# Graph layer and mixture of experts on one core: own rows loaded transposed, hidden bias by ScalarE, third and later items at the period's end

**Profiler page.** One profiled execution on the slowest core, in us unless ns is written; L12 is line 12 of the kernel. 1 busy time (PEld: TensorE's weight loads), 2 busy tenths in 40 slices (PEclk: granted clock), 3 DMA queues, 4 the chain that ended last, 5 costly groups with the idle time before them and its releaser, 6 DMA issues.

```text
span 1313.3 us, 28551 instructions
## 1 busy us (share of the span) xinstructions
PE 1208.3 (92%) x6699; PEld 1009.3 (77%) x6700; DVE 949.9 (72%) x3417; ACT 598.2 (46%) x1294; POOL 349.4 (27%) x336
## 2 busy tenths in 40 slices
PE   3299999999999999999999999999999999887557
PEld 2178888888888888888888888888888888776445
DVE  9777777777777777777777777777777777666433
ACT  2354444444444444444444444445555554545421
POOL 7532112211221122112211222122322222333420
PEclk9999999999999999999999999999999999887759
DMA  4323222222232223222222222222222222221100
GB/s 131 91 72 95 73 76 69 93 73 74 69 92 72 76 69 93 72 75 69 93 74 74 69 93 69 78 69 77 78 84 70 69 77 70 79 75 50 44 29 25
DMA packets 73015, 97.75 MB, mean 74 GB/s; under 512 B 29463, under 2 KB 39654, under 8 KB 72880
## 3 DMA queue, kind: packets, MB, share of 16 engines
q1 hardware_dynamic: 58120, 50.80, 14.0%
q0 software_dynamic: 14176, 45.64, 11.2%
q10 hardware_dynamic: 584, 0.07, 0.0%
HBM read 75.95 MB, written 20.60 MB: 74 GB/s over the span
## 4 chain that ended last, share of the span: by engine, by line
PE 87%; DVE 5%; ACT 3%; issue 2%; POOL 1%; DMA 1%; POOLq 0%; ACTq 0%; DVEq 0%; SPq 0%
PE h_ps L744 18%; PE z_ps L664 11%; PE z_ps L662 11%; PE z_ps L663 11%; PE t_ps L685 8%; PE y_ps L663 5%; PE y_ps L664 5%; PE y_ps L662 5%; PE r_ps L738 5%; PE m_ps L674 4%; PE h_ps L755 2%; PE y_ps L717 1%; ACT msg_hi L563 1%; DVE in_node L793 1%; POOL msg_lo L477 1%
## 5 line engine op out<-in xcount | busy, mean ns | idle before, releaser
L477 POOL TENSOR_TENSOR msg_lo<-msg,msg_hi 128x512 f16<-128x512 f32 x116 | 134.5, 1161 | 828.8 <-ACT msg_hi L563 828.6
L447 POOL DMA_INDIRECT in_node<-in_x,edge x158 | 159.2, 1008 | 40.4 <-issue 33.7
L662 PE MATMUL z_ps<-wg_hi,xt_hi 128*128 128x512 f32 x316 | 132.0, 418 | 0.2 <-issue 0.2
L867 DVE BATCH_NORM_STATS2 stat_e<-in_node 128x6 f32<-128x512 f32 x174 | 111.9, 683 | 23.3 <-DMA in_node<-in_x,edge_further 15.5
L664 PE MATMUL z_ps<-wg_hi,mt_lo 128*128 128x512 f32 x316 | 125.6, 398 | 0.0
L664 PE MATMUL z_ps<-wg_hi,xt_lo 128*128 128x512 f32 x316 | 125.4, 397 | 0.0
L663 PE MATMUL z_ps<-wg_lo,xt_hi 128*128 128x512 f32 x316 | 125.4, 397 | 0.0
L662 PE MATMUL z_ps<-wg_hi,mt_hi 128*128 128x512 f32 x316 | 124.8, 395 | 0.5 <-issue 0.5
L663 PE MATMUL y_ps<-w_lo,ht_hi 128*128 128x512 f32 x316 | 125.1, 396 | 0.0
L664 PE MATMUL y_ps<-w_hi,ht_lo 128*128 128x512 f32 x316 | 125.0, 396 | 0.0
L663 PE MATMUL z_ps<-wg_lo,mt_hi 128*128 128x512 f32 x316 | 124.7, 395 | 0.0
(11 more groups left out here) (158 smaller groups left out, 2875.8 us busy)
## 6 DMA issues: line engine op xcount, KB each, us to landing
x_in<-in_x SPq DMA_DIRECT2D x78, 256.0 KB, 2.6
out<-o_sb SPq DMA_DIRECT2D x78, 256.0 KB, 2.0
rdeg<-deg_rows SPq DMA_DIRECT2D x79, 64.5 KB, 2.9
in_node<-in_x,edge POOLq DMA_INDIRECT x158, 3.9
w_stage<-in_w_gnn SPq DMA_DIRECT2D x2, 1024.0 KB, 8.1
w_stage<-in_w SPq DMA_DIRECT2D x2, 1024.0 KB, 5.1
edge<-edge_list SPq DMA_DIRECT2D x79, 2.0 KB, 1.8
in_node<-in_x,edge_further POOLq DMA_INDIRECT x16, 3.5
```

The costliest lines, as they stand in the source:

```text
L447: pool.indirect_dma_start(out=raw[:, slot, a, :], out_offset=None, in_=x[:, :], in_offset=bass.IndirectOffsetOnAxis(ap=edges[:, a, 0:1], a ...
L477: pool.tensor_tensor(msg_lo[:, a, :], msg[:, a, :], msg_hi[:, a, :], op=ALU.subtract).then_inc(s_mlo, 1)
L662: nc.tensor.matmul(bank[:, :], hi[:, c, :], w_hi[:, w_from + c, :], start=start and c == 0, stop=False)
L867: dve.bn_stats(stat_e[:, a, :], raw[:, slot, a, :]).then_inc(s_es, 1)
```

**Old kernel.**

- time before, median of 3 runs: 1316.65 us (1314.07 to 1317.25)
- profiled execution: own time, span: 1314.92 us, 1313.3 us
- busy: TensorE, VectorE, ScalarE, GpSimd: 92%, 72%, 46%, 27%
- mean granted TensorE clock: 0.968
- a period in mid-run (router of one tile to router of the next, 600.55 to 615.14): 14.59 us
- TensorE's waits for `msg_lo` (GpSimd), in total: 47.3 us, 16 waits
- TensorE's first transposes of own rows begin at: 56.03 us
- items summed in all (79 first ones): 116
- trips (VectorE statistics: 174 of 512 elements are two for each of 87 rounds, 79 of them first rounds): 8, in the last five tiles

**Task.**

```python
m = layernorm(x)                                   # per row, no weights
mean = segment_sum(m[src], dst, N) / maximum(degree, 1)[:, None]
x = x + relu(concat([m, mean], -1) @ w.T)          # w: 512 x 1024
f = layernorm(x)
probs = softmax(f @ Wr + br)                       # 8 experts, the top 2 kept
h_e = relu(f @ W1[e] + b1[e])                      # 64 wide per expert, 8 x 64 = 512
x = x + sum_e gate_e * (h_e @ W2[e] + b2[e])
```

**Modification.**

- The host also passes x transposed. The own rows' columns are loaded by DMA into `xt_in` (four buffers) and split in two from there; normalising, transposing and the wait for `xn` are gone. The norm is put elsewhere: in the setup the own half of the GNN weights has its mean over the input features taken away (four fp32 matmuls with ones, four VectorE passes), and ScalarE multiplies the finished own product in PSUM by each row's factor before the product of the means is added.
- The hidden bank starts as a ScalarE copy of the bias rows; the matmul that wrote them is gone, with its preparation.
- The last quarter of the output product comes after the transposes of the normalised rows.
- The trips have statistics, scales, one-hot rows and counts of their own and stand at the end of the period on each engine: on TensorE behind the hidden product, on VectorE behind the routing, on ScalarE behind the softmax exponential, on GpSimd behind the gather for tile u+4.

The core of the diff ("..." where hunks or lines are left out):

```diff
@@ -358,6 +375,12 @@
                 n = rows_of(k, c)
                 sync.dma_start(x_in[0:n, c % 4, :], x[bass.ds(node_tile(k, c) * P, n), :]).then_inc(s_x[c % 4], 16)
 
+            def load_xt(k, c):
+                n = rows_of(k, c)
+                sync.dma_start(xt_in[:, c % 4, :, 0:n],
+                               xt[:, bass.ds(node_tile(k, c) * P, n)].rearrange("(a p) n -> p a n", p=P)
+                               ).then_inc(s_xt[c % 4], 16)
...
@@ -392,6 +417,8 @@
                     if cur:
                         wait_apart(sync, (s_x1, u + 1))
                         load_x(k, c + 4)
+                        wait_apart(sync, (s_xtlo, u + 1))
+                        load_xt(k, c + 4)
                 if prev:
                     n = rows_of(k, c - 1)
...
@@ -589,9 +626,14 @@
                     act.activation(ht_hi[:, :, :], t13_ps[:, :].rearrange("p (c n) -> p c n", c=KC), ACT.Copy).then_inc(s_hthi, 1)
                     act.wait_ge(s_gt, u)
                     act.activation(gt_rows[0:3 * X, :], r_ps[0:3 * X, 256:256 + P], ACT.Copy).then_inc(s_gtc, 1)
+                if cur:
+                    if isinstance(k, int) and c == 0:
+                        act.wait_ge(s_opened, 1)
+                    at_least(act, s_hg, u)
+                    act.activation(h_ps[:, :], b1_b[:, :], ACT.Copy).then_inc(s_biased, 1)
                 if nx2:
                     with act.If(items > 1):
-                        second_item(act, v, c + 2, further, lambda n: second(n, c % 2))
+                        second_item(act, v, c + 2, further, lambda n: second(n, c % 2, (c + 2) % 4))
                 if cur:
                     act.wait_ge(s_n2, NORM2_STEPS * u + 2)
                     act.activation(ln_v2[:, :], mv2[:, 1:2], ACT.Ln, bias=eps_col[:, 0:1]).then_inc(s_ln2, 1)
@@ -601,38 +643,36 @@
                     at_least(act, s_x2t, u)
                     act.activation(xn2[:, :], x1[:, c % 2, :], ACT.Identity, bias=shift2[:, 0:1],
                                    scale=rstd2[:, 0:1]).then_inc(s_xn2, 1)
-                if nx2:
-                    more_trips(act, v, items, further, (trips,), (trips,), trip(v, 2), lambda j, n: trip(v, 3)(n))
                 if cur:
                     act.wait_ge(s_x2t, u + 1)
                     at_least(act, s_h, u)
                     act.activation(x2t_hi[:, :, :], t2_ps[:, :].rearrange("p (c n) -> p c n", c=KC), ACT.Copy).then_inc(s_x2hi, 1)
+                if nx1:
+                    act.wait_ge(s_zk, u + 2)
+                    act.activation(z_ps[(c + 1) % 2][:, :], z_ps[(c + 1) % 2][:, :], ACT.Copy,
+                                   scale=scale[:, (c + 1) % 4, 0:1]).then_inc(s_zs, 1)
                 if nx2:
-                    act.wait_ge(s_xt, v + 1)
-
-                    act.activation(xt_hi[:, :, :], t13_ps[:, :].rearrange("p (c n) -> p c n", c=KC), ACT.Copy).then_inc(s_xthi, 1)
+                    act.wait_ge(s_xt[(c + 2) % 4], 16 * (uses(k, c + 2, 4) + 1))
+                    act.activation(xt_hi[:, :, :], xt_in[:, (c + 2) % 4, :, :], ACT.Copy).then_inc(s_xthi, 1)
                 if nx3:
-                    n = items_to(act, further, w)
-                    t = items_to(act, trips, w)
-                    guess_rstd(t, slice(0, LANES), w)
+                    guess_rstd(w, slice(0, LANES), w)
+                if cur:
+                    act.wait_ge(s_rt, ROUTE_STEPS * u + 2)
+                    act.activation(ex[:, :], lg[:, :], ACT.Exp, bias=neg_max[:, 0:1],
+                                   accum_out=ex_sum[:, 0:1]).then_inc(s_exp, 1)
                 if nx2:
+                    more_trips(act, v, items, further, (trips,), (trips,), trip(2), lambda j, n: trip(3)(n))
                     act.wait_ge(s_sum, act.snap(further) + (v + 1))
                     at_least(act, s_z, u + 1)
                     act.activation(mt_hi[:, c % 2, :, :], m_ps[:, :].rearrange("p (c n) -> p c n", c=KC), ACT.Copy,
                                    scale=1.0 / MSG_SCALE).then_inc(s_mthi, 1)
-                if cur:
-                    act.wait_ge(s_rt, ROUTE_STEPS * u + 2)
-                    act.activation(ex[:, :], lg[:, :], ACT.Exp, bias=neg_max[:, 0:1],
-                                   accum_out=ex_sum[:, 0:1]).then_inc(s_exp, 1)
                 if nx3:
-                    act.wait_ge(s_es, t * EDGE_STEPS + EDGE_STEPS)
-                    at_least(act, s_xt, w)
-                    act.activation(xn[:, :], x_in[:, (c + 3) % 4, :], ACT.Identity, bias=shift[:, 0:1],
-                                   scale=scale[:, 0:1]).then_inc(s_xn, 1)
-                    item_rows(n, (c + 3) % 2, 0, True)
-                    item_hi(n, (c + 3) % 2, 0, True)
-
-            act.wait_ge(s_small, 16 * 7)
+                    n = items_to(act, further, w)
+                    act.wait_ge(s_es, w * EDGE_STEPS + EDGE_STEPS)
+                    item_rows(n, (c + 3) % 2, 0, True, shift[:, (c + 3) % 4, 1:LANES], scale[:, (c + 3) % 4, 1:LANES])
...
@@ -645,6 +685,15 @@
                 for b, (c0, c1) in enumerate(blocks):
                     if c == c0:
                         pe.wait_ge(s_block, 2 * b + 2)
+                    if b == 0 and c == c1:
+                        pe.wait_ge(s_wg[0], 16)
+                        pe.wait_ge(s_const, 11)
+                        for a in range(KC):
+                            last = nc.tensor.matmul(z_ps[0][:, :], ones[:, :], w_stage[:, a, :],
+                                                    start=a == 0, stop=a == KC - 1)
+                        last.then_inc(s_wmean, 1)
+                        nc.tensor.matmul(h_ps[:, :], in_node[:, 0, :], in_node[:, 0:4, :].rearrange("p c n -> p (c n)"),
+                                         start=True, stop=True).then_inc(s_opened, 1)
                 last = nc.tensor.matmul(r_ps[0:TILES, 0:P], in_tile[:, c, :], in_node[:, c, :],
                                         start=(c == 0), stop=(c == EC - 1))
             last.then_inc(s_hist, 1)
...
@@ -695,9 +746,11 @@
                     if isinstance(k, int) and c == 0:
                         pe.wait_ge(s_wlo, 2 * KC)
                     pe.wait_ge(s_mtlo, u + 1)
-                    product(z_ps[c % 2], mt_hi[:, c % 2, :, :], mt_lo[:, c % 2, :, :], wg_hi, wg_lo, KC, False, True).then_inc(s_z, 1)
+                    pe.wait_ge(s_zs, u + 1)
+                    product(z_ps[c % 2], mt_hi[:, c % 2, :, :], mt_lo[:, c % 2, :, :], wg_hi, wg_lo, KC, False, True, True).then_inc(s_z, 1)
                 if prev:
...
@@ -707,7 +760,7 @@
                         pe.wait_ge(s_wlo, KC)
                     pe.wait_ge(s_xtlo, u + 2)
                     at_least(pe, s_x1, u)
-                    product(z_ps[(c + 1) % 2], xt_hi, xt_lo, wg_hi, wg_lo, 0, True, False)
+                    product(z_ps[(c + 1) % 2], xt_hi, xt_lo, wg_hi, wg_lo, 0, True, True).then_inc(s_zk, 1)
                 if prev:
                     if isinstance(k, int) and c == 1:
                         pe.wait_ge(s_wlo, 4 * KC)
...
@@ -715,24 +768,23 @@
                     at_least(pe, s_out, u - 1)
                     pe.wait_ge(s_gtc, u)
                     nc.tensor.matmul(y_ps[:, :], gt_rows[:, :], b2_rows[:, :], start=True, stop=False)
-                    product(y_ps, ht_hi, ht_lo, w2_hi, w2_lo, 0, False, True).then_inc(s_y, 1)
+                    product(y_ps, ht_hi, ht_lo, w2_hi, w2_lo, 0, False, True, chunks=range(KC - 1))
                 if cur:
                     pe.wait_ge(s_xn2, u + 1)
                     at_least(pe, s_x2lo, u)
                     transpose_rows(t2_ps, xn2[:, :]).then_inc(s_x2t, 1)
+                if prev:
+                    product(y_ps, ht_hi, ht_lo, w2_hi, w2_lo, 0, False, True, chunks=range(KC - 1, KC)).then_inc(s_y, 1)
                 if nx2:
-                    pe.wait_ge(s_xn, v + 1)
-                    at_least(pe, s_htlo, u)
-                    at_least(pe, s_xtlo, v)
-                    transpose_rows(t13_ps, xn[:, :]).then_inc(s_xt, 1)
                     at_least(pe, s_mtlo, v)
-                    sum_item(items_to(pe, further, v), 0, True)
-                    more_items(pe, v, items, c + 2, further, (), (),
-                               lambda n: sum_item(n, 1, False), lambda n: trip(n, ITEMS), lambda j, n: trip(n, 0))
+                    rows = ITEMS * (c % 2)
+                    sum_item(items_to(pe, further, v), 0, True, rows)
+                    with pe.If(items > 1):
+                        second_item(pe, v, c + 2, further, lambda n: sum_item(n, 1, False, rows))
                 if cur:
                     if isinstance(k, int) and c == 0:
                         pe.wait_ge(s_wlo, 3 * KC)
-                        pe.wait_ge(s_pre, 36)
+                        pe.wait_ge(s_pre, 32)
                     def route(part, start):
                         for c_ in range(KC):
```

(117 more changed lines are left out.)

126 lines of the change are left out of this document (65 added, 61 removed).

**Estimate beforehand.** TensorE was taken to bound mid-run, never waiting, so only work taken off it counts. Terms -43 (one-item tiles), -8 (second items), +14 (trips), +8 (setup) gave -29 us: 1,288 us, range 1,268 to 1,304.

**After the run.** The edit cost 1.9% of the run time.

The changed kernel takes 1341.77 us (median of four runs, 1339.08 to 1342.4) beside 1316.95 us for the kernel before: ratio 1.0189, 95% interval 1.0169 to 1.021. It is slower by about 25 us, where 29 us less had been forecast. The profiled execution has a span of 1337.5 us.

A forecast was written before the change was run, and what follows sets the result against it.

The forecast's parts named there:

- Trips cost only the tiles that have them: Moved trip code: extra TensorE wait charged to five tiles only, about 3.2 us each; ScalarE and VectorE have idle time otherwise.
- Bias matmul and own transposes save 0.74 us a tile: TensorE, mid-run: bias matmul 0.31 us and four own-row transposes 0.435 us go; 43 us over some 58 one-item tiles.
- With a second item most of the gain is lost: 8 us instead of 15: Last 20 tiles: ScalarE's bias copy, about 0.57 us, precedes the second norm's logarithm, leaving 8 us gain instead of 15.
- Trips cost about 14 us more: Five trip tiles: TensorE waits nearly the whole chain, about 3.2 us more each; 16 us less about 2.
- The setup costs 8 us: Before the histogram: four fp32 matmuls, up to 2.2 us each, and four VectorE passes add about 8 us.
- The way to a slower time: Later output product delays VectorE's split of x2, each tile's logits wait some 0.6 us more: about 1,335 us; slower 0.07.

**Why the prediction was wrong.**

The main cause of the slowdown is a stall of VectorE at the jump back of its loop. The change put the code of the trips at the end of VectorE's period. In the loop it is always skipped, since only the last five tiles have trips; but in the last of the loop's four periods the skip now comes directly ahead of the jump back, and VectorE then stands still for 3.1 to 3.6 us instead of 0.75 us. The next thing it has to do is the gated hidden rows, which TensorE transposes one product (2.8 us) later; TensorE waits 1.8 to 2.1 us, 16 times. Without the trip code in that one period the changed kernel took 1304.5 us instead of 1341.8, 0.991 of the kernel before. Skipped dummy code put at the same place of the kernel before took it from 1316.4 to 1340.1 us. The stall is not the whole miss: without it the change brings 12 us, where 29 us had been forecast, because the work taken off TensorE saved 35 us between tiles 0 and 71 and not 51 us.

- **Trips cost only the tiles that have them.** This step failed. The prediction charged the moved code to five tiles, and counted ScalarE's and VectorE's idle time as enough for all else. The code cost 16 periods in which it does nothing: between the router products of tiles 0 and 71 the changed kernel took 1045.7 us, and 1009.3 us without the trip code in the fourth period, 36 us of the 54 us between forecast and result. TensorE's waits for the hidden rows make up 31 us of that; in one of the 16 periods, from tile 54, its granted clock fell to 0.90 as well, and the period took 17.8 us. VectorE was 72% busy, so it looked free; but its chain from the routing to the hidden rows has only the time of one product before TensorE needs it.
- **Bias matmul and own transposes save 0.74 us a tile.** The mechanism held, the size was too large: 14.59 us fell to 13.90 to 14.06 us, by 0.53 to 0.69 us. The own transposes gave what was forecast for them: eight had held TensorE for 0.87 us, and the four that are left, with the slower first matmul behind them, hold it for 0.44 us. The bias matmul did not. From the router product to the next message product, where the bias matmul had taken 0.31 us, TensorE gained 0.11 us (4.11 to 4.00 us): the two hidden matmuls behind it went from 0.47 to 0.56 us, and the four narrow ones behind those from 0.36 to 0.46 us. Without the stall, tiles 0 to 50 gained 28.8 us, where 0.74 us for each of the 50 would be 37; the first of them, at a granted clock of 0.84, took 1.6 us more than before.
- **With a second item most of the gain is lost: 8 us instead of 15.** Right in kind, and the loss was larger than forecast. Where a second item comes, TensorE waits 0.4 to 0.5 us for the second norm's rows. ScalarE's new bias copy (0.58 us) stands ahead of them, and their transposes now come a quarter of the output product earlier; no run tells the two apart. A period with two items took 14.91 us at best instead of 15.01. Without the stall tiles 50 to 71 gained 6.1 us, but 3.4 us of that are in the five periods with one item among them and 1.9 us in the one from tile 70, ahead of the trips; the other 15, with two items, gained 0.8 us together.
- **Trips cost about 14 us more.** Right: 15.7 us between tiles 71 and 77. In a tile with one trip the chain from VectorE's first step to TensorE's first sum stayed at 6.65 us, and TensorE's wait in it grew from 3.44 to 7.23 us.
- **The setup costs 8 us.** Right: the first router product came 6.8 us later, and 7.5 to 9.0 us later in the four other runs with this setup, behind 5.59 us of matmuls for the means and 2.48 us on VectorE. The four products took 1.4 us each here, where up to 2.2 us had been allowed.
- **The way to a slower time.** The prediction named about 1,335 us, if the later output product delayed the split of x2. The time came out near that for another reason: among TensorE's waits none is for that split.

That it is the skip and not the loop's place in memory was tried both ways: moved to another slot, the loop of the changed kernel still stalled 3.2 to 3.55 us at each jump back, and that of the kernel before still 0.77 to 0.80 us. With the trip code a little further up, so that VectorE runs 2.1 us of routing between skip and jump, the stall fell to between 1.0 and 1.9 us and the time to 1310.0 us.

The trace also shows where those 3 us lie. The sequencer of VectorE, marked DVEq, has records of its own (count, shortest, median and longest duration in ns, first and last start in us). Here are the loop's branch and the first instruction at the loop's head, in the changed kernel and in the kernel before, and then the instruction packets from 579.3 to 582.5 us in the changed kernel:

```profile
L304 DVEq COMPARE_BRANCH  x1: 69/69/69, 579.9 to 579.9; - x1
L304 DVEq BRANCH_PREFETCH_HINT  x1: 55/55/55, 582.5 to 582.5; - x1
```

```profile
L287 DVEq COMPARE_BRANCH  x1: 69/69/69, 575.7 to 575.7; - x1
L287 DVEq BRANCH_PREFETCH_HINT  x1: 50/50/50, 576.2 to 576.2; - x1
```

```profile
q14 instruction: 1, 0.01, 0.6%
```

At all 16 jumps back the changed kernel has one packet of 8 KB that starts 1.1 to 1.4 us behind the skip; the loop's head begins 1.3 to 1.5 us after that packet has landed, 2.9 to 3.2 us behind the skip. The kernel before with the dummy code shows the same, 16 times, with the same times. The kernel before has such a packet too, behind the skip of its trip code in mid-period, but it has landed 5.6 us or more before the loop's head, and from the loop's branch to the head it takes 0.45 to 0.48 us instead of 2.2 to 2.5. Without trip code in the fourth period there is no such packet. With the trip code further up the time from skip to loop's head is still 2.9 to 3.3 us with one item, and the routing covers part of it; that kernel's loop is as long as the changed kernel's, so it is the distance from the skip that counts and not the length. So each stalled jump back sits out a fetch of instructions that follows the skip. The count of packets alone does not tell this: it is 134 in the changed kernel, 136 with the dummy code and 134 with the trip code further up, but 137 in the kernel before with its loop moved, which has no stall at the jump back.

The Trainium skill (Runtime: NRT & Kernel Launch, section "Instruction fetch mechanics") says that a taken branch whose target is not among the two blocks held makes the engine wait for a fetch. The runs agree as far as each of the 16 stalled jumps back of the changed kernel has a fetch just ahead of the loop's head, and those of the kernel before and of the changed kernel without the trip code there have none. Which block that fetch brings, and why the jump has to wait for it, no record shows; that is left open.

**What to carry to other kernels.**

Code that is never executed has a price where it stands: before conditional code is moved, look at what the engine must do right behind it and who waits for that, and keep it away from a loop's jump back. In a profile such a cost shows as idle time with "issue" before the first instruction of the loop body, in every n-th period only; so compare the periods one by one, not their mean, and look up the sequencer's records of the loop's own line. An engine's busy share says nothing on this: VectorE's was 72% before and 71% after.

**What the runs showed of the hardware.**

- A jump back of VectorE's loop (some 340 to 350 executed instructions on record for each pass, the sequencer's included): 0.75 to 0.80 us idle with a prefetch hint at the loop's head (BRANCH_PREFETCH_HINT in the rows above) and the nearest skipped code 8 us or more ahead, 3.1 to 3.6 us with code skipped directly ahead of it, 4.0 to 4.6 us with that and without the hint.
- Code skipped directly ahead of a jump back: one instruction packet of 8 KB behind the skip and 2.9 to 3.2 us from skip to loop's head with the hint, two packets and 3.9 to 4.5 us without it, at each of 16 jumps back.
- Skipping the trip code costs VectorE 0.34 to 0.84 us in each period of the loop even without a jump back (0.13 to 0.66 us without the hint).
- Both kernels whose loop was moved to another place stalled once at the loop's entry too, 3.35 and 3.05 us.
